# Expert outputs through device memory, four weight buffers, the residual ahead of the gather, and an attention loop written out

## The edit

All tiles but the last (layer 0) or the last two (layer 1) are no longer combined by TensorE. Their output is copied from PSUM to y_out and stored as rows in device memory (outputs_at). GpSimd gathers the rows of all tokens by indirect DMA into y_in, and VectorE adds them to the PSUM banks, which hold the residual and the combined last tiles, and writes X. The rows of the last tiles in outputs_at are stored zeros. The residual matmuls stand ahead of the first gather, and the slot row's product behind it. Layer 1 has four weight buffers in place of two, and its tiles are written out on all engines. TensorE's attention loop over three sequences is written out.

```diff
+LAST = (1, 2)
-        wg = [part(at, KD, I1) for at in (17, 48)]
-        wu = [part(at, KD, I1) for at in (19, 50)]
-        wd = [part(at, IB, D) for at in (21, 52)]
+        wg = [part(at, KD, I1) for at in (17, 48, 23, 0)]
+        wu = [part(at, KD, I1) for at in (19, 50, 54, 2)]
+        wd = [part(at, IB, D) for at in (21, 52, 64, 4)]
...
+            def store_output(l, t):
+                wait_in_loop(y_written[l], t + 2)
+                to = outputs_at[l].rearrange("(t p) d -> t p d", p=P)
+                to = to[t] if isinstance(t, int) else to[bass.ds(t, 1)].rearrange("o p d -> (o p) d")
+                sp.dma_start(to, y_out).then_inc(y_stored[l], 16)
...
+            for t in range(TILES):
+                if t + 1 < TILES:
+                    token_rows(1, t + 1)
+                if 1 <= t <= TILES - LAST[1]:
+                    store_output(1, t - 1)
+                ahead = t + NF - 1
+                if NF <= ahead < TILES:
...
+                    sp.wait_ge(down_done, t + 2)
+                    small_loads(ahead % NF, e)
...
+            def gather_outputs(l):
+                pool.wait_ge(y_stored[l], (TILES - LAST[l] + 1) * 16)
+                for b in range(B):
+                    pool.indirect_dma_start(y_in[:, b], None, outputs_at[l],
+                                            bass.IndirectOffsetOnAxis(ap=slot_int[:, b:b + 1], axis=0))\
+                        .then_inc(y_loaded[b], 16)
...
+            def add_expert_output(l, b):
+                dve.wait_ge(y_loaded[b], 16 * l + 16)
+                dve.wait_ge(combined[l], LAST[l] + b)
+                dve.tensor_tensor(X[:, b], ps[:, 4 + b], y_in[:, b], ALU.add).then_inc(y_added[l], 1)
+                if l == 0:
+                    dve.wait_ge(y_added[l], b + 1)
...
             def tile_output(l, t):
+                dve.wait_ge(y_stored[l], t * 16 + 16)
+                dve.tensor_copy(y_out, ps[:, 2]).then_inc(y_written[l], 1)
...
-            with pe.Fori(0, B - 1) as b:
+            for b in range(B - 1):
                 for i in range(2, H + 2):
                     head(b * H + i, i, b * G, b * 2 * H + (PROLOGUE + tiles_before(i)),
...
+            def residual():
+                for b in range(B):
+                    pe.matmul(ps[:, 4 + b], ident[:], X[:, b], start=True, stop=False, skip_group_check=True)
...
             tiles2.wait_read(pe, "oneT")
+            residual()
+            gather(0)
             slot_product(tiles2, 0)
-            gather(0)
 
             pe.wait_ge(b2_loaded, 16)
             for b in range(B):
-                pe.matmul(ps[:, 4 + b], ident[:], X[:, b], start=True, stop=False)
-                pe.matmul(ps[:, 4 + b], onehotT[:, b * P:(b + 1) * P], b2, start=False, stop=True)
+                pe.matmul(ps[:, 4 + b], onehotT[:, b * P:(b + 1) * P], b2, start=False, stop=False, skip_group_check=True)
             with pe.Fori(0, TILES) as t:
...
-                    if q == 0:
-                        combine(0, t)
                     project(t, q)
-            combine(0, TILES)
+            combine(0, 0)
...
-                turn_tokens(1, t + 1)
-                combine(1, t)
+                if t + 1 < TILES:
+                    turn_tokens(1, t + 1)
+                if t == TILES - 1:
+                    combine(1, 0)
+                pe.wait_ge(y_written[1], t + 1)
...
+            for t in range(TILES):
+                small_expert(t)
+            combine(1, 1)
```

More of the change, by code:

```diff
@@ L224, in build @@
         pick = part(39, B, P)
-        put = overlay("put", 40 * 2 * KB, [P, T], F32R)
+        put = [overlay(f"put{n}", (40 - n) * 2 * KB, [P, T], F32R) for n in range(2)]
         y_hi = overlay("y_hi", 41 * 2 * KB, [P, D], F32R)
@@ L229, in build @@
         slot_row = part(42, T)
-        slot_diag = part(43, B, P)
+        slot_diag = part(46, B, P)
+        y_out = part(35, D)
+        y_in = xnT
         rows_in = part(43, D)
@@ L233, in build @@
         slot_int = overlay("slot_int", 182 * KB + 128, [P, B], mybir.dt.int32)
+        outputs_at = [nc.dram_tensor(f"outputs_at{n}", (TILES * P, D), F32, kind="Internal").ap() for n in range(2)]
         tokens_at = [nc.dram_tensor(f"tokens_at{n}", ((TILES + 1) * P, D), F32, kind="Internal").ap() for n in range(2)]
@@ L246, in build @@
         ident_r = overlay("ident_r", 179 * KB + 512, [P, P], F32R)
-        wg = [part(at, KD, I1) for at in (17, 48)]
-        wu = [part(at, KD, I1) for at in (19, 50)]
-        wd = [part(at, IB, D) for at in (21, 52)]
+        wg = [part(at, KD, I1) for at in (17, 48, 23, 0)]
+        wu = [part(at, KD, I1) for at in (19, 50, 54, 2)]
+        wd = [part(at, IB, D) for at in (21, 52, 64, 4)]
+        NF = len(wg)
         sgF = part(25, IB, P)
@@ L333, in build @@
         put_ready = [sem("put_ready0"), sem("put_ready1")]
-        tile_step = [sem("tile_step0"), sem("tile_step1")]
         gathered = [sem("gathered0"), sem("gathered1")]
@@ L340, in build @@
         y_rounded = [sem("y_rounded0"), sem("y_rounded1")]
+        y_stored = [sem("y_stored0"), sem("y_stored1")]
+        y_loaded = [sem(f"y_loaded{b}") for b in range(B)]
+        y_added = [sem("y_added0"), sem("y_added1")]
         y_written = [sem("y_written0"), sem("y_written1")]
         combined = [sem("combined0"), sem("combined1")]
-        x_copied = sem("x_copied")
-        out_copied = [sem("out_copied_act"), sem("out_copied_dve")]
         mask_rounded = sem("mask_rounded")
@@ L353, in build @@
         row0_written = sem("row0_written")
-        wF_loaded = [sem("wF_loaded0"), sem("wF_loaded1")]
+        wF_loaded = [sem(f"wF_loaded{n}") for n in range(NF)]
         choice_ready = sem("choice_ready")
@@ L384, in build @@
         plan2 += turn_plan("n2") + [(("gate0", b), "dve") for b in range(B)]
-        plan2 += [("rank", "dve"), ("oneT", "act"), ("slot_row", "dve")]
+        plan2 += [("rank", "dve", 0), ("oneT", "act", 1), ("slot_row", "dve", 2)]
         tiles2 = Tiles(s2, plan2)
@@ L416, in build @@
         plan3 = small_plan("3") + small_plan("4") + turn_plan("n5")
-        plan3 += [(("gate1", b), "dve") for b in range(B)] + [("rank", "dve"), ("slot_row", "dve")]
+        plan3 += [(("gate1", b), "dve") for b in range(B)] + [("rank", "dve", 0), ("slot_row", "dve", 2)]
         tiles3 = Tiles(s3, upper_banks(plan3))
@@ L483, in _ @@
                     sp.dma_start(to[t * P:(t + 1) * P], zeros[:]).then_inc(zeros_stored, 16)
+            for l, to in enumerate(outputs_at):
+                for t in range(TILES - LAST[l], TILES):
+                    sp.dma_start(to[t * P:(t + 1) * P], zeros[:]).then_inc(zeros_stored, 16)
             with sp.Fori(0, B - 1) as b:
@@ L531, in tile_loads @@
                     quarter_loads(e, q)
+                store_output(0, t - 1)
             sp.wait_ge(scattered[0], 16 * B)
-            tiles2.wait_read(sp, "slot_row")
             with sp.Fori(1, E) as t:
@@ L551, in small_loads @@
                       .then_inc(wF_loaded[n], 16)
-            for n in range(2):
-                sp.wait_ge(down_done, n + 1)
-                small_loads(n, n)
+            for t in range(NF):
+                if t == 3:
+                    sp.wait_ge(tiles3.ready, tiles3.number[("k4", G - 1)] + 1)
+                small_loads(t, t)
             sp.wait_ge(scattered[1], 16 * B)
[L557 to L569, removed]
+            for t in range(TILES):
[5 more added lines that the diff above has]
+                if NF <= ahead < TILES:
+                    if ahead == E:
+                        sp.wait_ge(experts_known[1], 1)
+                    sp.wait_ge(down_done, t + 2)
+                    e = ahead if ahead < E else \
+                        sp.value_load(expert_int[0:1, ahead - E:ahead - E + 1], min_val=0, max_val=E - 1)
+                    small_loads(ahead % NF, e)
             for b in range(B):
-                sp.wait_ge(out_copied[b % 2], b // 2 + 1)
+                sp.wait_ge(y_added[1], b + 1)
                 sp.dma_start(out[b], X[:, b]).then_inc(stored, 16)
@@ L578, in scatter_tokens @@
             def scatter_tokens(l):
-                pool.wait_ge(zeros_stored, 2 * (TILES + 1) * 16)
+                pool.wait_ge(zeros_stored, (2 * (TILES + 1) + sum(LAST)) * 16)
                 pool.wait_ge(slot_known[l], 1)
@@ L654, in _ @@
                 .then_inc(masks_made, 1)
-            pool.iota(own[:], [[0, 8]], base=0, channel_multiplier=1, allow_small_or_imprecise_dtypes=True)\
+            pool.iota(own[:], [[-P, 8]], base=(TILES - 1) * P, channel_multiplier=1, allow_small_or_imprecise_dtypes=True)\
                 .then_inc(masks_made, 1)
@@ L675, in _ @@
             scatter_tokens(0)
+            gather_outputs(0)
             for st in ("3", "4"):
@@ L684, in _ @@
             scatter_tokens(1)
+            gather_outputs(1)
         @block.scalar
@@ L864, in _ @@
                 tile_tokens(0, t + 1)
-            act.wait_ge(combined[0], TILES + 1)
-            for b in range(B):
```

(71 more changed lines are left out.)

## The program it belongs to

```python
# each of the 512 tokens t has one expert e(t): the arg max of its gate logits
# layer 0 (hidden width 2048):
h = relu(xn @ w1[e] + b1[e]);  x = x + h @ w2[e] + b2[e]
# layer 1 (hidden width 256), gate value g(t), a sigmoid:
g = xn @ w_gate[e].T; u = xn @ w_up[e].T; x = x + (g * sigmoid(g) * u) @ w_down[e].T
```

## Where the time went without the edit

| what | value |
|---|---|
| median of 3 runs | 1664.49 us (1663.33 to 1665.01) |
| the profiled execution's own time | 1668.64 us |
| span of the profile | 1666.9 us |
| TensorE matmul busy | 1543.3 us (93%) |
| VectorE, ScalarE, GpSimd busy | 638.4, 518.7, 207.9 us |
| chain that ended last | PE 86%, DVE 7%, ACT 3%, issue 2%, POOL 2%, DMA 0% |
| the combine line, L1782 | 96 matmuls with y_hi and 96 with y_lo |

### Its profile

The page is one execution under the profiler, slowest core; times in us unless marked ns, Lnnn a source line. Parts: engine busy times, 40 slices in busy tenths (PEclk is TensorE's granted clock), DMA queues, the critical chain, the costliest instruction groups (busy, mean ns, idle before and its releaser), DMA issues.

```text
span 1666.9 us, 26551 instructions
## 1 busy us (share of the span) xinstructions
PE 1543.3 (93%) x10356; PEld 1091.6 (65%) x10356; DVE 638.4 (38%) x1112; ACT 518.7 (31%) x1054; POOL 207.9 (12%) x360
## 2 busy tenths in 40 slices
PE   7999999999999999998997889999999989787798
PEld 5876676757676677754457457777777646443686
DVE  5244633454445534444668320000000025436333
ACT  3244533453344534443343101111111114224111
POOL 4211511123111511100011010000000002102000
PEclk9999999999999999999898869999999989999799
DMA  5141201131012201133000535777787510100174
GB/s 217 52 158 54 95 19 27 26 110 37 21 26 69 84 17 27 25 132 140 1 0 16 217 128 208 281 301 265 293 310 263 210 49 1 76 1 1 39 250 172
DMA packets 43131, 184.05 MB, mean 110 GB/s; under 512 B 7576, under 2 KB 7704, under 8 KB 27680
## 3 DMA queue, kind: packets, MB, share of 16 engines
q1 hardware_dynamic: 42400, 180.62, 30.3%
q0 software_dynamic: 640, 2.10, 0.3%
HBM read 156.47 MB, written 9.44 MB: 100 GB/s over the span
## 4 chain that ended last, share of the span: by engine, by line
PE 86%; DVE 7%; ACT 3%; issue 2%; POOL 2%; DMA 0%; DVEq 0%; SPq 0%; ACTq 0%
PE ps L1791 9%; PE ps L1801 9%; PE ps L1578 8%; PE ps L1532 8%; PE ps L1507 8%; PE ps L1533 7%; PE ps L1534 7%; PE ps L1499 6%; PE ps L1569 6%; PE ps L1589 4%; PE ps L1782 3%; PE ps L1932 2%; POOL arena L682 2%; PE ps L1491 1%; ACT probs L739 1%
## 5 line engine op out<-in xcount | busy, mean ns | idle before, releaser
L1054 DVE TENSOR_REDUCE negmax<-ps 128x1 f32<-128x1024 f32 x128 | 151.2, 1220 | 70.7 <-PE ps L1569 70.5
L1791 PEld LDWEIGHTS ps<-arena,w1q 128*128 128x128 f32 x1408 | 162.3, 192 | 16.1 <-issue 16.1
L1791 PE MATMUL ps<-arena,w1q 128*128 128x128 f32 x1408 | 162.6, 275 | 0.0
L1578 PEld LDWEIGHTS ps<-ident,probs 128*128 128x128 f32 x1024 | 112.2, 144 | 75.2 <-issue 74.7
L1578 PE MATMUL ps<-ident,probs 128*128 128x128 f32 x1024 | 158.7, 289 | 0.1
L1801 PE MATMUL ps<-arena 128*128 128x512 f32 x352 | 158.3, 592 | 0.0
L1062 DVE COPY probsT<-ps 128x512 f32<-128x512 f32 x128 | 87.9, 686 | 177.9 <-PE ps L1578 177.5
L1532 PE MATMUL ps<-w_hi,ctx_hi 128*128 128x256 f32 x512 | 149.5, 292 | 6.8 <-DVE V L1046 6.0
L739 ACT ACTIVATE probs<-ps,negmax 128x1024 f32<-128x1024 f32 x128 | 141.6, 1113 | 18.5 <-PE ps L1578 18.5
L1534 PE MATMUL ps<-w_hi,ctx_lo 128*128 128x256 f32 x512 | 144.8, 283 | 0.0
L1533 PE MATMUL ps<-w_lo,ctx_hi 128*128 128x256 f32 x512 | 144.8, 283 | 0.0
(11 more groups left out here) (247 smaller groups left out, 2306.7 us busy)
## 6 DMA issues: line engine op xcount, KB each, us to landing
w1q<-in_w SPq DMA_DIRECT2D x44, 1026.0 KB, 5.5
arena<-in_w SPq DMA_DIRECT2D x44, 1024.0 KB, 7.5
ctx_raw<-in_ctxT SPq DMA_DIRECT2D x16, 1024.0 KB, 5.0
K_rows<-K_tile SPq DMA_DIRECT2D x256, 64.0 KB, 2.0
tokens_at<-zeros SPq DMA_DIRECT2D x24, 256.0 KB, 3.2
arena<-tokens_at SPq DMA_DIRECT2D x22, 256.0 KB, 3.4
arena<-in_wg SPq DMA_DIRECT2D x11, 512.0 KB, 3.5
arena<-in_wu SPq DMA_DIRECT2D x11, 512.0 KB, 4.4
```

The costliest lines, as they stand in the source:

```text
L1054: ins = dve.tensor_reduce(negmax[:, i % 2, 1 + c:2 + c], ps[:, 2 * c:2 * c + 2], AX.XY, ALU.max)
L1578: ins = pe.transpose(ps[:, 4 + q % 2, (c % 4) * P:(c % 4 + 1) * P], probs[:, c * P:(c + 1) * P], ident[:])
L1791: ins = pe.matmul(ps[:, q % 2, m * P:(m + 1) * P], w1q[q][:, k * FQ + m * P:k * FQ + (m + 1) * P], xg[:, k], start=(k == 0), stop=(k == KD ...
```

## On the chip

New time over old: 0.9681, so faster.

The kernel after takes 1612.67 us in the median of 4 runs (1609.02 to 1614.01), the kernel before beside it 1664.26 us: a ratio of 0.9681, 95% interval 0.9658 to 0.9704, 51.6 us off. Timed again in a later job it took 1614.25 us against 1667.46 us, a ratio of 0.9668 (0.9628 to 0.9708).

A forecast was written before the change was run, and what follows sets the result against it. TensorE was taken to bound the kernel in both mixtures, with DMA not waited for. Terms 20.4 + 18.3 + 5 + 4 + 8 - 1 - 3 = 51.7 us off gave 1613 us, range 1603 to 1630.

The forecast's parts named there:

- First mixture: Layer 0: 11 of 12 combines leave TensorE's chain at 1.85 us each, 20.4 us off; stores and gathers run beside the tiles.
- The strongest way to the other side: First mixture's weight stream cannot follow shorter tiles and attention code starves TensorE's sequencer: some 1680 us; slower overall given 0.03.
- Its other half: Attention: straight code starves TensorE's sequencer by some 4 us in each of the 48 heads; no separate chance given.
- The additions: Before the next layer norm: four serial additions may add 1 us.
- The order ahead of the mixtures: Ahead of both mixtures: residual falls into waits and the gather no longer awaits the slot row; 5 us and 4 us off.
- the hidden residual: Four residual products of 1.06 us fall into a 3.8 us hole in layer 0; 3.44 us into layer 1's routing wait.
- the slot row's wait: Ahead of the mixtures: the gather no longer waits for the slot row, whose 2.09 us product comes later, not away.
- The attention loop: TensorE's attention: two idle turns of 3.10 and 3.45 us go, about 7 us, plus 1 us of lower-clock matmuls.
- Second mixture: Layer 1: 10 of 12 combines go at 1.83 us each, 18.3 us off; 3 us given back.
- VectorE's gated product: Second mixture: now hidden behind only 0.44 us of transposes, it costs perhaps 0.2 us a tile, 2 us.
- late rows: Second mixture: row loads queue behind weight loads, costing 1 us.

## Afterwards

### Why the prediction was right, and which terms were off

**The cause.** The main cause is that TensorE no longer brings tiles back to token order. TensorE was the chain of both mixtures. Each of 21 combines (8 matmuls of 512 columns) cost it 1.83 to 1.85 us in every tile, 39 us in all. The traces give back 20.35 us of that in the first mixture and 12.7 us in the second. The kernel before with only these combines left out, and nothing in their place, took 1636.83 us against 1667.17 us, 30.3 us less (21 to 35 by the interval), although in its second mixture tiles waited for weights; in its trace the two mixtures were 18.9 and 7 us shorter. Two other parts, timed alone: with the residual and slot row in their old places the kernel after is 13.5 us slower, and the attention loop written out in the kernel before is worth 10.0 us. The three add up to 53.8 us; the whole measured 53.2 us. That closeness is luck: the medians compared scatter by 5 us or so, and the four weight buffers, worth 9.7 us in the kernel after, are in none of the three.

**First mixture: 20.4 us predicted, 20.35 us in the traces.** It was argued that nothing new would come between the tiles, as the store and the gathers run beside them. TensorE is busy for the whole of 1000 to 1280 us in both traces, while the weight stream rose from 277 to 311 GB/s and the DMA share from 0.74 to 0.83. The stores of the outputs landed in 9.8 us (median) behind the weights, well inside a tile of 28.5 us. The strongest way to the other side, that the weight stream could not keep up, did not occur. Its other half, straight attention code that starves TensorE's sequencer by 4 us a head, did not either: that code alone made the kernel before 10.0 us faster. Its price was wrong as well, as 4 us in each of 48 heads are 192 us, and 1680 us is only 67 above 1613.

**The additions: 1 us of cost predicted, 1.0 us measured** between the last combine of layer 0 and the next routing. In the trace they run one after the other, about 1.3 us apart with their statistics.

**The order ahead of the mixtures: 9 us predicted, 13.5 us with the old order put back.** The old order of residual and slot row is meant; in the traces of before and after the two stretches differ by 6.1 and 6.7 us. The sum had the hidden residual and the slot row's wait, but carried the gather's time over from before. In the kernel before TensorE came to the gather after idling for 4.4 and 5.3 us ahead of the slot row, and ran it at a granted clock of 0.64, in 6.02 and 5.50 us; in the kernel after the residual fills the idle stretch, and the gather takes 3.57 and 3.73 us at 1.00. The residual itself pays for it: its 8 matmuls took 6.72 us in layer 0 and 6.06 us in layer 1, where they had taken 4.0 and 3.4 us. The prediction let it fall into the hole at the old 1.06 us a product. It outlasted the hole: the gather, whose input had been ready for 2.7 us in layer 0 and 0.3 us in layer 1, began 14.5 us behind the one-hot of the routing in layer 0, as in the kernel before, and 12.1 us in place of 14.5 in layer 1. So layer 0 gained nothing from the slot row's wait; its 6.1 us are some 2.4 us of the gather and, net of the slot row's 0.9 us, 3.7 us of residual that no longer stands behind it. The Trainium skill, in TensorE: Matmul & The Clock Gate, section What's actually happening, says that the throttled rate is the default and activity releases it; by that the trace agrees, 0.50 in the hole and 1.00 after the residual.

**The attention loop: 8 us predicted, 10.0 us measured (ratio 0.9939, interval 0.9913 to 0.9965, or 6 to 14 us).** This is the kernel before with the loop written out; the kernel after with the loop put back lost 8.4 us. The two stops of 3.10 and 3.45 us went, and so did the low clock behind them: after the first, 267 to 274 us, the clock of before stood at 0.50 and then 0.68. The Trainium skill, in Runtime: NRT & Kernel Launch, section Instruction fetch mechanics, says that a taken branch to code outside the fetched window stalls until it is fetched. The trace agrees in that the stops stand only where the loop turns back; straight code in the same place has none.

**Second mixture: the step that failed.** It was: 18.3 us of combines go, and 3 us come back, 0.2 us a tile for VectorE's gated product and 1 us for late rows. Measured: 12.7 us net, so 5.6 us came back. What came back was in fact larger, since the end of the kernel also became 1.2 us shorter (last combine's first matmul to the end of the span, 7.28 us before and 6.03 after). That makes 6.8 us, and it is seven or eight tiles that were 0.47 us longer than their matmuls had been, and 3.2 us of late rows. Both terms were mis-sized.

- A tile without a row wait lasts 6.2 us, not the 5.93 us of the prediction (5.73 us of matmuls and 0.2). In the timeline of the kernel after the 0.60 us of transposes begin at 1538.30, VectorE's second product runs from 1538.57 to 1538.99, and the first down projection matmul starts at 1539.14. That is 0.2 us of waiting, as predicted. But the four matmuls then take 1.96 us in the chain, 0.24 us more than in the kernel before: their stationary operand is the product just written, so its load can no longer run under the combine's matmuls. The loads of that operand (PEld) and the matmuls, in the kernel before and in the kernel after:

```profile
1580.48 0.41 PEld L1939 LDWEIGHTS ps<-arena 128*128 128x128 f32 x2
1580.70 1.88 PE L1939 MATMUL ps<-arena 128*128 128x512 f32 x4
```

```profile
1539.11 0.30 PEld L1970 LDWEIGHTS ps<-arena 128*128 128x128 f32 x2 [0.45 <-issue]
1539.14 1.96 PE L1970 MATMUL ps<-arena 128*128 128x512 f32 x4 [0.24 <-DVE arena L1493]
```

  The tiles of the kernel after that waited for their rows, and so had the product ready, took 1.72 to 1.76 us again. The Trainium skill, in TensorE: Matmul & The Clock Gate, section Step-by-step: what each phase is for, describes weight loads as pulled ahead of running matmuls; the trace agrees for tiles whose operand is ready, and shows the load in the open where it isn't.
- The rows of the next tile came late in three tiles, 3.2 us in all (2.3 us in another execution), against 1 us predicted. The shortest way to see it is who waited:

```profile
PE ps L1799 <- DMA arena<-tokens_at: 3.2, 3, 2.0
...
PE ps L1970 <- DVE arena L1493: 1.4, 6, 0.2
```

One wait, of about 1 us, is for the rows of the second tile: the scatter ends no earlier, but the first tile does. The other two are row loads issued behind 1.5 MB of weights. All of them are here, and each has 5.2 to 5.7 us before it is needed; these two took 5.85 and 7.38 us from issue to landing, in a stretch (1550 to 1575 us) in which the DMA engines were 91% busy. In the kernel before the median was 3.3 us, and a load issued at 1594.37 us was needed 6.7 us later. With two weight buffers, where the tiles are longer, only the wait for the second tile's rows was left (1.3 us). That the weights ahead make the rows late is read from the order of issue; no run took the weights away.

The total came out right, 1613 us predicted and 1612.67 us measured, with errors that partly cancel: in the timed runs the order and the loop brought 4.5 and 2 us more than their terms, in the traces the second mixture brought 2.6 us less. That the total was off by so little is luck in part. Taken from the traces, with the 10.0 us timed for the loop in place of the 15.1 us between these two executions, the parts come to 10.0 + 6.1 + 20.4 - 1.0 + 6.7 + 12.7 = 54.9 us, 3 us more than the sum of the prediction.

**What the buffers do.** The prediction gave the four weight buffers no term. They decide the second mixture: with two of them the kernel after took 1623.90 us (median of three executions; a fourth took 2909.13 us, from a cause that is open), 9.7 us more, and nine tiles waited 10.8 us in all for their weights; with four none did. The 12.7 us of the second mixture hang on them, as with two buffers it took 92.8 us, against 92.0 in the kernel before.

### What to carry to other kernels

Work removed from the engine on the chain comes back in full only where its inputs keep pace: ask of each stage what arrives next once a tile is shorter, and give it the buffers in the same change. Put work that depends on nothing new into the holes of the matmul engine, ahead of the work that waits. It is free only as far as the hole reaches, and it runs there at the lower clock (6.72 us of residual in a hole of 3.8 us), but here the gather behind it ran at full clock. Before an engine's work is taken out, look at what it was covering, such as the load of a stationary operand that has only just been written.

### What the runs showed of the hardware

- A hole of 4 to 5 us cost more than its own length. Behind it the gather ran in 5.4 to 6.8 us in the traces of four kernels, and in 3.57 to 3.84 us once the hole was filled.
- Executions of the same attention code reached the routing of layer 0 at 970.22 and 962.33 us. A difference of 15 us between two single traces held only 10 us of the change.
- An engine's loop that turns back only twice cost 10 us, and it showed as "issue" ahead of one line, twice.
